# Softmax groups divided before the value product: exponentials times inverted group sums, with the values held as weights (cross-attention, 16 sequences on 8 cores)

## The chip, the cores and the metric

One Trainium2 chip, all 8 of its cores, each with 2 of the 16 sequences and with the whole weights. Nothing is exchanged between cores. The metric is the device time in microseconds of the slowest core; everything is in 32-bit floats.

## The reference

Four softmax attentions over one context share the queries and are added; the heads are 20 of 16 columns.

```
q = heads(hidden_states @ to_q_w)                       # 2 x 128 rows a core, 320 columns
h_g = softmax(q @ k_g.T / 4) @ v_g                      # for each of four groups g of context tokens:
      # text 77 tokens, object 4, others 4, image 43, each group with key and value weights of its own
out = (merge(h_txt) + merge(h_obj) + merge(h_oth) + merge(h_ip)) @ to_out_w + to_out_b + hidden_states
```

## The kernel before

The kernel is written by engine, with every wait by hand. One pass does everything for both batches b of a core. The context tokens are laid out as 77 text, 43 image, 4 object, 4 others, so the 128 tokens fill the partitions.

The 20 heads are in 5 units of four heads (UNITS), two units to a chunk c of 128 columns; the third chunk has one unit (number 4). A unit's heads lie in two strips of 32 rows, j = 0 and 1, with e = 0 and 1 inside each: queries and keys are stored so that a product over 32 rows gives one head, and products on four different strips are issued one after the other (`scores_of_both`, `scores_and_turned`, `turned_both`: 16 products each, 8 for each of two units).

Stages, in TensorE's order: 44 warm-up products; queries, turned by transposes; keys; image values; then for each unit the scores with queries on the partitions, their maxima over each group on VectorE (`maxima`, three reductions), the maxima put into spare columns of the queries and turned with them (`turn_maxima`, one for each chunk, copied by ScalarE), and the scores again, now with tokens on the partitions (`turned_score`), out of which the maxima are taken by the product itself. ScalarE makes exponentials of these (`exponentials`) into pT, tokens on partitions.

The value product (`value_half`, L358) holds a head's exponentials, 128 x 128, as weights and streams 80 columns of vbd: for each of the four groups the head's 16 value columns, zero outside the group's tokens, and a column that counts the group's tokens, from which the sums come. VectorE inverts the sums and multiplies (`normalise`, L597 and L599), GpSimd adds the four groups in two steps (`sum_groups`, L686 and L690), VectorE adds those of the last unit (`last_sum`), TensorE turns the heads (`turn_heads`), ScalarE copies them, and TensorE multiplies by the output weights (`output`, L372). The result is added to the input and the bias (`result`, L613) and stored.

Values: image values for both batches at once (86 rows), text values for each batch (77 rows), four products each (L276); the two small groups by products into four strips of 32 outputs (`small_part`, L236) and one that adds them (`small_sums`, L287). ScalarE and VectorE copy them into vbd, the image rows go there by two SyncE transfers (L203). The SyncE queue issues in order: queries, context, key weights, small keys' weights, values' weights (image first), small values' weights; then it waits for the image values, moves them (L203), and loads the output weights, the input rows and the bias.

## Time and profile before

| | us |
|---|---|
| three runs: median (lowest to highest) | 56.31 (56.25 to 56.96) |
| the profiled execution, its own time | 55.76 |
| its span, slowest core (core 2) | 54.0 |
| spans of the eight cores | 53.2 to 54.0 |
| granted TensorE clock, mean of each core | 0.988 to 1.000 |
| busy: TensorE, VectorE, ScalarE, GpSimd | 48.5, 25.7, 16.6, 13.4 |

The span is counted from a core's first instruction to its last; the own time of an execution is longer than its longest span, here by 1.76 us. The profile is of core 2. A 32-bit product is two records of matmul in the trace, and a transpose is one. Weight loads (PEld) overlap products.

### The profile page before, as it was taken

The numbers are of one execution on the slowest core, as the hardware profiler recorded it, in microseconds if no ns is written. First come the engines' busy times: TensorE is split into PE (matmuls) and PEld (weight loads), VectorE is DVE, ScalarE is ACT, GpSimd is POOL, SyncE is SP. The second block draws the span as 40 slices with busy tenths as digits, with TensorE's granted clock in tenths as the row PEclk, the third lists the DMA queues.
The fourth block names the chain that finished last, engine by engine and source line by source line (L and its number), as shares of the span: only waits on it lengthen the run. The fifth ranks groups of instructions, "written<-read, shape, count | busy, mean of one in ns | idle before, by whom it ended". The sixth has DMA issues, their size and how long they took to land.

```text
span 54.0 us, 1118 instructions; the slowest of 8 cores (53.2 to 54.0 us)
## 1 busy us (share of the span) xinstructions
PE 48.5 (90%) x452; PEld 37.2 (69%) x452; DVE 25.7 (48%) x68; ACT 16.6 (31%) x32; POOL 13.4 (25%) x23
## 2 busy tenths in 40 slices
PE   2999999579999989999999999999999988989900
PEld 2999656359999426675466549999999978765400
DVE  2910050844535960309900729953975355855330
ACT  0270003488000053030153647641641932031200
POOL 6920072048560000000000000006216074980000
PEclk9999999999999999999999999999999999999997
DMA  0499999999999999930488520000000000000033
GB/s 0 114 275 151 248 301 297 269 357 327 336 304 312 307 349 376 379 144 12 71 260 175 152 81 17 6 0 0 12 0 0 0 0 0 0 0 0 0 123 120
DMA packets 3116, 7.93 MB, mean 147 GB/s; under 512 B 466, under 2 KB 1256, under 8 KB 3112
## 3 DMA queue, kind: packets, MB, share of 16 engines
q1 hardware_dynamic: 2888, 7.70, 46.7%
q10 hardware_dynamic: 224, 0.18, 1.7%
q8 instruction: 3, 0.05, 0.4%
q14 instruction: 1, 0.01, 0.0%
HBM read 7.44 MB, written 0.33 MB: 144 GB/s over the span
## 4 chain that ended last, share of the span: by engine, by line
PE 69%; DMA 17%; SPq 3%; DVE 3%; ACT 2%; issue 1%
DMA wk<-in_wk 17%; PE ps_o L358 11%; PE ps_p L276 9%; PE ps_s L292 7%; PE ps_t L372 7%; PE ps_p L358 5%; PE ps_t L256 5%; PE ps_t L265 5%; PE ps_t L276 4%; PE ps_p L346 3%; PE ps_p L236 3%; PE ps_t L299 2%; PE ps_o L236 2%; PE ps_s L225 1%; PE ps_o L271 1%
## 5 line engine op out<-in xcount | busy, mean ns | idle before, releaser
L686 POOL TENSOR_TENSOR oh<-og 128x256 f32<-128x256 f32 x4 | 2.9, 726 | 25.8 <-DVE og L599 25.8
L588 DVE TENSOR_REDUCE q_pad<-ps_s 128x8 f32<-128x616 f32 (+1 forms) x8 | 4.9, 654 | 5.7 <-PE ps_s L292 3.9
L358 PE MATMUL ps_o<-vbd,pT 128*128 128x80 f32 x56 | 7.2, 274 | 0.0
L358 PEld LDWEIGHTS ps_o<-vbd,pT 128*128 128x128 f32 x56 | 6.8, 192 | 0.3
L379 PE MATMUL ps_s<-zeros 128*128 128x128 bf16 x44 | 4.8, 309 | 1.0 <-DVE zeros L621 1.0
L276 PE MATMUL ps_p<-wv,cc 128*86 128x320 f32 (+1 forms) x16 | 5.1, 442 | 0.2 <-ACT ks_part L534 0.2
L379 PEld LDWEIGHTS ps_s<-zeros 128*128 128x128 bf16 x44 | 4.6, 150 | 1.0 <-DVE zeros L621 1.0
L292 PEld LDWEIGHTS ps_s<-kx,qs 32*128 32x128 f32 x64 | 3.9, 186 | 1.5 <-issue 0.9
L292 PE MATMUL ps_s<-kx,qs 32*128 32x128 f32 x64 | 4.6, 283 | 0.0
L299 PE MATMUL ps_t<-qt,kx 32*128 32x128 f32 x64 | 4.6, 283 | 0.0
L708 POOL COPY wkh<-wk 128x256 f32<-128x256 f32 x4 | 3.3, 855 | 4.0 <-DMA wk<-in_wk 4.0
L372 PE MATMUL ps_t<-wo,oT 128*128 128x320 f32 (+1 forms) x12 | 4.0, 452 | 0.1
L256 PE MATMUL ps_t<-cc,wkh 128*128 128x154 f32 x24 | 3.6, 301 | 0.4 <-DVE wkh L619 0.3
L299 PEld LDWEIGHTS ps_t<-qt,kx 32*128 32x128 f32 x64 | 3.9, 186 | 0.1
L216 PE MATMUL ps_o<-xq 128*128 128x320 f32 (+1 forms) x12 | 3.8, 453 | 0.0
L521 ACT ACTIVATE pT<-ps_t 128x1024 f32<-128x1024 f32 x3 | 3.1, 1024 | 2.4 <-PE ps_t L299 2.4
L256 PEld LDWEIGHTS ps_t<-cc,wkh 128*128 128x128 f32 x24 | 3.2, 190 | 0.8 <-DVE wkh L619 0.5
L619 DVE COPY wkh<-wk 128x256 f32<-128x256 f32 x4 | 2.3, 624 | 2.4 <-DMA wk<-in_wk 2.4
L358 PE MATMUL ps_p<-vbd,pT 128*128 128x80 f32 x24 | 3.4, 278 | 0.0
L276 PEld LDWEIGHTS ps_p<-wv,cc 128*86 128x86 f32 (+1 forms) x16 | 2.2, 151 | 1.7 <-DMA wv<-in_wv 0.4
L358 PEld LDWEIGHTS ps_p<-vbd,pT 128*128 128x128 f32 x24 | 3.0, 191 | 0.2
L599 DVE TENSOR_TENSOR og<-ps_o,rz 128x256 f32<-128x256 f32 x7 | 3.0, 425 | 0.2
(88 smaller groups left out, 71.4 us busy)
## 6 DMA issues: line engine op xcount, KB each, us to landing
wks<-in_wks SPq DMA_DIRECT2D x2, 640.0 KB, 11.3
wv<-in_wv SPq DMA_DIRECT2D x2, 640.0 KB, 13.5
wvs<-in_wvs SPq DMA_DIRECT2D x2, 640.0 KB, 15.6
wk<-in_wk SPq DMA_DIRECT2D x2, 384.0 KB, 9.6
xq<-in_xq SPq DMA_DIRECT2D x2, 288.0 KB, 4.0
cc<-in_cc SPq DMA_DIRECT2D x1, 512.0 KB, 7.5
wk<-in_wk SPq DMA_DIRECT2D x2, 256.0 KB, 8.6
wo<-in_wo SPq DMA_DIRECT2D x1, 320.0 KB, 3.2
```

The source lines that it names most:

```text
L216: mm = nc.tensor.matmul(ps_o[:, b, 0:C], xq[k][:, b * S:(b + 1) * S], xq[k][:, T2:T2 + C], start=(k == 0), stop=(k == 1))
L256: nc.tensor.matmul(key_columns(c, 0, N_TXT), k_weights(0, k, c), cT[:, k, 0:B * N_TXT].rearrange("p (b t) -> p b t", b=B), start=(k == 0), ...
L276: mm = nc.tensor.matmul(to[0:keys.stop - keys.start, 0:C], cT[:, k, keys], w[:, k, :], start=(k == 0), stop=(k == KC - 1))
L292: return nc.tensor.matmul(scores_at(n)[:, j, i * S:(i + 1) * S], qs[c][strip_of(n, j), i, :], kx[strip_of(n, j), e, c, b, :], start=True, ...
L299: return nc.tensor.matmul(turned_scores(n)[:, j, i * S:(i + 1) * S], kx[rows, e, c, b, :], qt[c][rows, i, :], start=True, stop=True)
L358: mm = nc.tensor.matmul(heads_at(n, b)[:, j * 2 + e, :], pT[:, n, j, e * B + b, :], vbd[:, b, :, h * HD:(h + 1) * HD], start=True, stop=True)
L372: mm = nc.tensor.matmul(outputs_of(b), oT[0:XC[c], c, b, :], wo[0:XC[c], c, :], start=(c == 1), stop=(c == NC - 1))
L379: nc.tensor.matmul(ps_s[:, 0, 0:128], zeros[:, :], zeros[:, :], start=True, stop=True)
L521: nc.scalar.activation(pT[:, n, :, :, :].rearrange("p j n q -> p (j n q)"), turned_scores(n)[:, :, :].rearrange("p j n -> p (j n)"), ACT.E ...
L588: nc.vector.tensor_reduce(view(q_pad[:, first + g:], (STRIP, 2), (Q_B, EB), (1, 1)), src[:, :, k0:k1], AX_X, ALU.max, negate=True)
L599: nc.vector.tensor_tensor(og[:, n, heads, :, :], heads_at(n, b)[:, :, 0:G * HD].rearrange("p j (g d) -> p j g d", g=G), rz[:, n, heads, :] ...
L708: nc.gpsimd.tensor_copy(to, of).then_inc(wk_last, 1)
```

## The change

The exponentials become the streamed operand, and the division by the group sums is done on them. For each chunk, `sum_groups` multiplies pT (streamed) by sum_of, a 128 x 32 matrix that picks the groups, into a strip of 32 outputs; VectorE inverts these sums, 128 query columns (`invert_sums`); `spread_inverses` multiplies them back onto the tokens (products over 32 rows); VectorE multiplies pT by that in place (`divide`, 1024 columns). Then `heads_of` holds a head pair's values (v_pad, 128 x 32) as weights, streams the divided exponentials, and gives the heads already summed over groups and already turned, in strips of 32 outputs. The heads' transposes, the sums of groups on GpSimd and VectorE and the copies into vbd are gone.

The chunks are worked in the order 2, 1, 0, the units' scores in the order 4, 0, 3, 2, 1. The values are computed as 128 tokens at once and 118 rows in four strips; ScalarE copies them, SyncE moves them into token order, and GpSimd spreads them into v_pad. The output weights are loaded ahead, and the last chunk's are placed twice, for rows 0 to 63 and 64 to 127. The division of units 0 and 1 is split by batch (`divide_batch`, 512 columns), batch 0 of both units first, and the heads of a batch wait for their own two. The warm-up has 38 products.

Not shown below: tiles and semaphores that are declared anew; `in_slots`, which lists the three copies that lay 320 value columns into the strips; g_pad and its transposes, four in place of two, from which spread_of is copied (512 columns in place of 256); GpSimd's memsets and the copy that sets sum_of; `turn_maxima` and `maxima_out`, whose tile is now chosen by chunk.

```diff
-N_WARM = 44
+N_WARM = 38
...
+N_A = 128
+N_LEFT = B * N_TXT - N_A
+ROWS_B = TOK + B * N_IP
+UNITS_OF = ((0, 1), (2, 3), (4,))
 NU = len(UNITS)
-SCORED = (1, 0, 3, 2, 4)
+CHUNKS = (2, 1, 0)
+SCORED = (4, 0, 3, 2, 1)
+TURNED = (4, 2, 3, 0, 1)
+NORMED = (4, 2, 3, 0, 1)
+SLOTS = STRIPS * STRIP
...
...
         def scores_at(n):
-            return ps_o if n == 0 else ps_s
+            return {4: ps_s, 0: ps_o, 3: ps_s, 2: ps_t, 1: ps_t}[n]
         def turned_scores(n):
-            return ps_s if n == NU - 1 else ps_t
-                return ps_t[:, 0, b * S:(b + 1) * S]
+            return {4: ps_s, 2: ps_p, 3: ps_o, 0: ps_s, 1: ps_p}[n]
+        def maxima_at(c):
+            return {2: ps_p, 1: ps_o, 0: ps_s}[c][:, 0, :]
+        def sums_at(c):
+            return {2: ps_t, 1: ps_o, 0: ps_p}[c][:, 0, :]
+        def spread_at(n):
+            return {4: ps_t, 2: ps_o, 3: ps_s, 0: ps_o, 1: ps_p}[n]
...
-            for g in (1, 0):
+            for g in range(2):
                 sp.dma_start(wv[g][:, :, :], wv_d[g]).then_inc(w_v[g], 16)
             for g in range(2):
                 sp.dma_start(wvs[:, g, :, :], wvs_d[g]).then_inc(w_vs[g], 16)
+            for c in range(2):
+                sp.dma_start(wo[:, c, :], wo_d[0:256].rearrange("(i c d) n -> c i d n", c=2, d=HD)[c]).then_inc(w_o, 16)
+            for b in range(B):
+                sp.dma_start(wo[b * 64:b * 64 + XC[2], 2, :], wo_d[256:C]).then_inc(w_o, 16)
+            sp.wait_ge(va_out, 2)
+            sp.dma_start(v_all[0:N_A - N_TXT, 1, :], v_a[N_TXT:N_A, :]).then_inc(v_in[1], 16)
+            sp.wait_ge(vb_out, 1)
+            for b in range(B):
+                sp.dma_start(v_all[N_TXT:N_BIG, b, :], v_b[TOK + b * N_IP:TOK + (b + 1) * N_IP, :]).then_inc(v_in[b], 16)
+            sp.dma_start(v_all[N_A - N_TXT:N_TXT, 1, :], v_b[0:N_LEFT, :]).then_inc(v_in[1], 16)
             sp.wait_ge(cleared, 1)
-            sp.wait_ge(vip_out, 1)
-                sp.dma_start(vbd[N_TXT:N_BIG, b, 1, :], vip[b * N_IP:(b + 1) * N_IP, :]).then_inc(v_in, 16)
-            sp.dma_start(wo[:, 0:2, :], wo_d[0:256].rearrange("(k p) n -> p k n", p=128)).then_inc(w_o, 16)
-            sp.dma_start(wo[0:XC[2], 2, :], wo_d[256:C]).then_inc(w_o, 16)
+            sp.wait_ge(small_out, 1)
+            for b in range(B):
+                sp.dma_start(v_pad[N_BIG:S, b, :, :], v_small[b * TOK:b * TOK + N_SML, :, :]).then_inc(v_small_in[b], 16)
...
+            def values_a(steps):
                 for k in steps:
+                    mm = nc.tensor.matmul(ps_p[:, 1, 0:C], cT[:, k, 0:N_A], wv[0][:, k, :],
                                           start=(k == 0), stop=(k == KC - 1))
+                if k == KC - 1:
+                    mm.then_inc(va_done, 1)
+            def values_b(steps):
+                for k in steps:
+                    nc.tensor.matmul(ps_p[0:N_LEFT, 0, 0:C], cT[:, k, N_A:B * N_TXT], wv[0][:, k, :],
+                                     start=(k == 0), stop=(k == KC - 1))
+                    for first in range(TOK, ROWS_B, TOK):
+                        rows = slice(first, min(first + TOK, ROWS_B))
+                        tokens = slice(B * N_TXT + rows.start - TOK, B * N_TXT + rows.stop - TOK)
+                        mm = nc.tensor.matmul(ps_p[rows, 0, 0:C], cT[:, k, tokens], wv[1][:, k, :],
+                                              start=(k == 0), stop=(k == KC - 1))
+                if k == KC - 1:
+                    mm.then_inc(vb_done, 1)
...
+            def sum_groups(c):
+                for i in range(EB):
+                    for j in range(2):
+                        for n in UNITS_OF[c]:
+                            mm = nc.tensor.matmul(sums_at(c)[strip_of(n, j), 0:S], sum_of[:, i, :], pT[:, n, j, i, :],
+                                                  start=(i == 0), stop=(i == EB - 1))
+                mm.then_inc(z_done, 1)
+            def spread_inverses(c):
+                for i in range(EB):
+                    for j in range(2):
+                        for n in UNITS_OF[c]:
+                            rows = strip_of(n, j)
+                            mm = nc.tensor.matmul(spread_at(n)[:, j, i * S:(i + 1) * S], spread_of[rows, i, :],
+                                                  rz[rows, c, :], start=True, stop=True)
+                            if i == EB - 1 and j == 1:
+                                mm.then_inc(z_spread, 1)
+            def heads_of(c, b):
                 for e in range(2):
+                    for strip in range(4):
+                        n, j = UNITS_OF[c][1 - strip // 2], strip % 2
+                        first = (4 * c + strip) * STRIP
+                        mm = nc.tensor.matmul(ps_s[strip * STRIP:(strip + 1) * STRIP, b, 0:S],
+                                              v_pad[:, b, e, first:first + STRIP], pT[:, n, j, e * B + b, :],
+                                              start=(e == 0), stop=(e == 1))
+                mm.then_inc(ot_done, 1)
+            def heads_of_last():
+                for e in range(2):
+                    for b in range(B):
+                        for j in range(2):
+                            rows = slice(b * 64 + j * STRIP, b * 64 + (j + 1) * STRIP)
+                            first = (8 + j) * STRIP
+                            mm = nc.tensor.matmul(ps_p[rows, 1, 0:S], v_pad[:, b, e, first:first + STRIP],
+                                                  pT[:, NU - 1, j, e * B + b, :], start=(e == 0), stop=(e == 1))
+                mm.then_inc(ot_done, 1)
+            def output_of_last():
+                for b in range(B):
+                    rows = slice(b * 64, b * 64 + XC[2])
+                    nc.tensor.matmul(outputs_of(b), oT2[rows, :], wo[rows, 2, :], start=True, stop=False)
...
             pe.wait_ge(ks_out, 1)
             small_keys()
+            pe.wait_ge(w_v[0], 16)
+            values_a(range(1))
+            for c in range(NC):
+                pe.wait_ge(qs_out[c], 1)
             pe.wait_ge(kx_out, 2 * NC + 2)
+            scores_of_both(4, 0)
+            values_a(range(1, KC))
+            pe.wait_ge(s_max, 1)
+            turn_maxima(2)
+            scores_of_both(3, 2)
+            pe.wait_ge(va_out, 2)
             for g in range(2):
                 pe.wait_ge(w_vs[g], 16)
+                mm = small_part(g, wvs, ps_p[:, 1, :])
             mm.then_inc(vs_done, 1)
+            pe.wait_ge(w_v[1], 16)
             pe.wait_ge(m_out, 1)
+            values_b(range(KC))
             pe.wait_ge(vs_out, 1)
             pe.wait_ge(sel_set, 1)
             small_sums()
+            pe.wait_ge(s_max, 4)
+            turn_maxima(1)
+            scores_and_turned(1, 4)
+            pe.wait_ge(m_out, 2)
+            pe.wait_ge(vb_out, 1)
+            pe.wait_ge(small_out, 1)
+            turned_both(2, 3)
+            pe.wait_ge(s_max, 5)
             pe.wait_ge(t_exp, 1)
+            turn_maxima(0)
             pe.wait_ge(sums_set, 1)
+            sum_groups(2)
             pe.wait_ge(t_exp, 2)
             pe.wait_ge(m_out, 3)
+            turned_both(0, 1)
             pe.wait_ge(t_exp, 3)
+            sum_groups(1)
+            pe.wait_ge(z_inv, 1)
+            spread_inverses(2)
+            pe.wait_ge(z_inv, 2)
+            pe.wait_ge(t_exp, 4)
+            spread_inverses(1)
+            pe.wait_ge(t_exp, 5)
+            sum_groups(0)
+            pe.wait_ge(p_norm, 1)
+            for b in range(B):
+                pe.wait_ge(v_spread[b], 1)
+                pe.wait_ge(v_small_in[b], 16)
+            heads_of_last()
+            pe.wait_ge(w_o, 64)
             pe.wait_ge(ot_out, 1)
+            output_of_last()
+            pe.wait_ge(z_inv, 3)
+            pe.wait_ge(p_norm, 2)
+            spread_inverses(0)
+            pe.wait_ge(p_norm, 3)
+            for b in range(B):
+                heads_of(1, b)
+            for b in range(B):
+                pe.wait_ge(ot_out, 2 + b)
                 output(1, b)
+            for b in range(B):
+                pe.wait_ge(p_norm, 5 + 2 * b)
+                heads_of(0, b)
+            for b in range(B):
+                pe.wait_ge(ot_out, 4 + b)
                 output(0, b)
...
+            act.wait_ge(va_done, 1)
+            nc.scalar.activation(v_a[64:128, :], ps_p[64:128, 1, 0:C], ACT.Copy).then_inc(va_out, 1)
+            nc.scalar.activation(v_all[0:N_TXT, 0, :], ps_p[0:N_TXT, 1, 0:C], ACT.Copy).then_inc(va_out, 1)
+            maxima_out(2)
+            act.wait_ge(vs_done, 1)
+            nc.scalar.activation(vs_part[:, :], ps_p[:, 1, 0:C], ACT.Copy).then_inc(vs_out, 1)
+            act.wait_ge(vb_done, 1)
+            nc.scalar.activation(v_b[:, :], ps_p[0:ROWS_B, 0, 0:C], ACT.Copy).then_inc(vb_out, 1)
+            maxima_out(1)
+            exponentials(4)
+            exponentials(2)
             maxima_out(0)
+            exponentials(3)
             exponentials(0)
             exponentials(1)
+            act.wait_ge(ot_done, 1)
+            nc.scalar.activation(oT2[:, :], ps_p[:, 1, 0:S], ACT.Copy).then_inc(ot_out, 1)
+            for c in (1, 0):
+                for b in range(B):
+                    heads_out(c, b)
...
+            def invert_sums(c):
+                rows = pair_rows(c)
+                dve.wait_ge(z_done, CHUNKS.index(c) + 1)
+                nc.vector.reciprocal(rz[rows, c, :], sums_at(c)[rows, 0:S]).then_inc(z_inv, 1)
+            def divide(n):
+                dve.wait_ge(z_spread, NORMED.index(n) + 1)
+                flat = pT[:, n, :, :, :].rearrange("p j i q -> p (j i q)")
+                nc.vector.tensor_tensor(flat, flat, spread_at(n)[:, :, :].rearrange("p j n -> p (j n)"),
+                                        ALU.mult).then_inc(p_norm, 1)
...
+            def divide_batch(n, k, b):
+                if b == 0:
+                    dve.wait_ge(z_spread, NORMED.index(n) + 1)
+                part = view(pT[:, n, 0, b, :], (EB * S, 2), (B * S, 2), (1, S))
+                nc.vector.tensor_tensor(part, part, view(spread_at(n)[:, 0, b * S:], (512, 2), (B * S, 2), (1, S)),
+                                        ALU.mult).then_inc(p_norm, 1)
...
+            for to, of in in_slots(v_small, ps_p[0:B * TOK, 1, 0:C]):
+                copied = nc.vector.tensor_copy(to, of)
+            copied.then_inc(small_out, 1)
+            maxima(1)
+            invert_sums(2)
+            invert_sums(1)
+            divide(4)
+            divide(2)
+            invert_sums(0)
+            divide(3)
+            for b in range(B):
+                for k, n in enumerate(UNITS_OF[0]):
+                    divide_batch(n, k, b)
...
+            pool.wait_ge(va_out, 2)
+            for b in range(B):
+                pool.wait_ge(v_in[b], 16 * (1 + 2 * b))
+                for to, of in in_slots(v_pad[0:N_BIG, b, :, :], v_all[0:N_BIG, b, :]):
+                    copied = nc.gpsimd.tensor_copy(to, of)
+                copied.then_inc(v_spread[b], 1)
...
```

## Rows read from the trace of the kernel before

**Rows 1.** The head of the page and the engines' busy time.

```profile
span 54.0 us, 1118 instructions; the slowest of 8 cores (53.2 to 54.0 us)
PE 48.5 (90%) x452; PEld 37.2 (69%) x452; DVE 25.7 (48%) x68; ACT 16.6 (31%) x32; POOL 13.4 (25%) x23
```

**Rows 2.** Busy time by stretch, core 2; PEclk is the granted clock.

```profile
17.50:23.20 5.70, 5.49 (x42) 2.93 (x42) 2.69 (x8) 1.12 (x3) 0.00 (x0) 1.00 0.97 352
...
44.76:51.30 6.54, 6.31 (x34) 4.45 (x34) 3.62 (x10) 1.25 (x5) 2.83 (x4) 1.00 0.00 0
```

**Rows 3.** The chain that ended last, in order of time: start, length.

```profile
by line: DMA wk<-in_wk 16.6%; PE ps_o L358 10.8%; PE ps_p L276 8.8%; PE ps_s L292 7.4%; PE ps_t L372 6.9%; PE ps_p L358 5.5%; PE ps_t L256 5.3%; PE ps_t L265 4.9%; PE ps_t L276 4.3%; PE ps_p L346 3.2%; PE ps_p L236 2.6%; PE ps_t L299 2.4%; 
...
2.58 8.97 DMA wk<-in_wk
11.58 0.40 DVE wkh L619
...
21.54 0.57 PE ps_o L271 x6
...
23.25 0.31 PE ps_s L292 x2
...
24.35 2.31 PE ps_t L276 x8
...
27.71 1.21 PE ps_o L236 x16
...
33.44 1.50 PE ps_o L358 x12
34.94 0.62 PE ps_p L346 x4
...
51.26 0.49 DVE res L613
```

**Rows 4.** Busy time by stretch, core 1, before the keys.

```profile
9.00:12.00 3.00, 1.59 (x11) 1.10 (x10) 1.68 (x8) 1.78 (x5) 0.54 (x1) 1.00 1.02 312
```

**Rows 5.** Timeline, core 2: start, length, what; in brackets the idle time before.

```profile
20.23 0.77 PEld L276 LDWEIGHTS ps_p<-wv,cc 128*86 128x86 f32 x4 [0.44 <-DMA wv<-in_wv]
...
22.15 0.44 DVE L577 SCALAR_TENSOR_TENSOR kx<-ps_o,half_of,ind 128x48 f32<-128x48 f32 x2 [2.40 <-PE ps_o L271]
...
24.39 1.22 DVE L588 TENSOR_REDUCE q_pad<-ps_s 128x8 f32<-128x616 f32 x2 [1.79 <-PE ps_o L292]
...
25.53 0.21 DVE L590 TENSOR_REDUCE q_pad<-ps_s 128x16 f32<-128x64 f32 x1
```

**Rows 6.** Groups of instructions by form: busy us, mean ns, idle before.

```profile
L521 ACT ACTIVATE pT<-ps_t 128x1024 f32<-128x1024 f32 x3 | 3.1, 1024 | 2.4 <-PE ps_t L299 2.4
...
L597 DVE RECIPROCAL rz<-ps_o 128x16 f32<-128x16 f32 x7 | 1.8, 254 | 2.1 <-PE ps_o L358 2.1
...
L613 DVE TENSOR_TENSOR res<-ps_t,xb 128x320 f32<-128x320 f32 x2 | 1.0, 492 | 1.4 <-PE ps_t L372 1.3
...
L505 ACT ACTIVATE vbd<-ps_t 77x320 f32<-77x320 f32 x1 | 0.4, 433 | 3.0 <-PE ps_t L276 3.0
...
L708 POOL COPY wkh<-wk 128x256 f32<-128x256 f32 x4 | 3.3, 855 | 4.0 <-DMA wk<-in_wk 4.0
```

**Rows 7.** SyncE's queue in the timeline: start, length of the issue.

```profile
23.81 1.35 SPq L203 DMA_DIRECT2D vbd<-vip  x2
...
26.92 0.43 SPq L207 DMA_DIRECT2D bias<-in_bo  x1
```

**Rows 8.** Transfers by issuing line, with the median us from issue to landing.

```profile
wo<-in_wo SPq DMA_DIRECT2D x1, 320.0 KB, 3.2
xn<-in_xn SPq DMA_DIRECT2D x1, 320.0 KB, 7.0
bias<-in_bo SPq DMA_DIRECT2D x1, 160.0 KB, 6.8
...
wo<-in_wo SPq DMA_DIRECT2D x1, 80.0 KB, 6.8
```

More of the change, by code:

```diff
@@ L28 @@
 NC = 3
-OW = 80
 TOK = 32
@@ L122, in build @@
             sem(n) for n in ("ident_set", "g_set", "half_set", "sel_cleared", "sel_set", "cleared", "sums_set"))
+        sum_cleared = sem("sum_cleared")
+        v_spread, v_small_in = [sem(f"v_spread{b}") for b in range(B)], [sem(f"v_small_in{b}") for b in range(B)]
         q_done, q_out = [sem(f"q_done{b}") for b in range(B)], [sem(f"q_out{b}") for b in range(B)]
@@ new lines, in spread_inverses @@
+            def spread_inverses(c):
+                for i in range(EB):
+                    for j in range(2):
[5 more added lines that the diff above has]
+                                mm.then_inc(z_spread, 1)
@@ L660, in _ @@
             small_keys_out()
-            for n in SCORED[:3]:
+            for n in SCORED[:4]:
                 maxima(n)
@@ L708, in _ @@
                     nc.gpsimd.tensor_copy(to, of).then_inc(wk_last, 1)
-            for n in range(NU - 1):
-                sum_groups(n)
+            pool.wait_ge(cleared, 1)
+            pool.wait_ge(va_out, 2)
[4 more added lines that the diff above has]
+                copied.then_inc(v_spread[b], 1)
             pool.wait_ge(xn_in, 16)
```

250 lines of the change are left out of this document (53 added, 197 removed).

## The prediction

> **What bounds the kernel now.** I read the page's head first: the span is 54.0 us and TensorE is busy for 90% of it [rows 1]. The table by stage then says where that share means something: from 17.5 us on it is busy nearly throughout, at a granted clock of 1.00 [rows 2]. The chain of waits confirms it. Up to 11.58 us the chain is the transfer of the key weights, then a VectorE copy; from there it runs through TensorE almost without a break until the last addition at 51.26 us [rows 3]. So what the change does to ScalarE, VectorE, GpSimd or the queues counts only where TensorE comes to wait for it, and I price TensorE's stages first and lay the others' due times beside them.
>
> **Prices of TensorE work, from the chain.** A full-width product of 320 columns: four in 2.31 us, 0.58 each. Sixteen score products of 128 columns in four strips of 32 rows: from 23.25 to 24.35, 1.10 us, 0.069 each, against about 0.21 alone (0.58 × 128/320 = 0.23). Eight products of 320 columns into four strips of 32 outputs (L236): 1.21 us, so four run side by side in that direction also. Four transposes: 0.62. The value products of before, 80 columns with the exponentials as weights: six in 1.50 us, 0.25 each [rows 3].
>
> **The front.** Six warm-up products fewer, a wider memset and copy for the spreading rows, two more small transposes: all lie before 11.58 us, where the chain is the weights' transfer [rows 3], and the changed SyncE order leaves everything up to the key weights alone. Cost 0. The gaps of TensorE there grow by about 0.6 us; a core that worked only 1.59 of 3.00 us there kept the clock at 1.00 [rows 4], so I price no slower clock. If the cover were gone, the front would pay for the two transposes and the longer copy, some 0.5 us.
>
> **Up to the first scores.** Before, TensorE does four products of the image values (4 × 0.58 = 2.3 us) around the small keys (0.57), and the first scores start at 23.25 [rows 3]. The small keys' copies on VectorE (0.44 us from 22.15) come before the scores may start [rows 5]. After, the small keys go first, at about 20.3; their products with fill take about 0.75 us, the copies run from 21.1 to 21.55, one value product lies beside them (its weights landed by 20.23, as the wait before the first value product shows [rows 5], and they are now first in that queue place). Scores start at 21.65: **1.6 us earlier**. Three value products are only moved behind the scores, and are counted next.
>
> **From the first scores to the last product.** TensorE's list after, in us:
> - 5 double score stages × 1.10 = 5.5, as before; 3 turns of the maxima × 0.62 = 1.86, as before.
> - Values: three full products 1.73; small parts 1.21; sixteen narrow ones (the second value matrix in four strips) 2 × 1.21 = 2.42; the small sums 0.54.
> - Group sums (outputs in strips of 32): 16 products 1.10 twice; the last chunk's eight are only two abreast, 4 × 0.21 + 0.2 fill = 1.05.
> - Spreading of the inverses (32-row strips, as the scores): 1.05 + 1.10 + 1.10 = 3.25.
> - Heads: eight for the last chunk 0.6, and 2 × 1.10.
> - Output: the last chunk's two now lie in different halves of the rows, 0.58 for both; the other four 2.32.
>
> The sum is 25.5. Removed are forty value products (40 × 0.217 = 8.7, L358 having 16% of the span in the chain), six transposes of heads, and eight of twelve full value products.
>
> **Where TensorE waits for others.** Followed through with VectorE and ScalarE durations [rows 5, 6]: scores of unit 1 end at 32.3, their maxima take 1.22 + 0.21 = 1.43 us, so the turn of chunk 0 starts at 33.85, and TensorE waits 0.45. The value copies on ScalarE (0.43 each) are done by 25.5 and by 30.5, before their waits. Exponentials (1.02 each) of units 4, 2, 3, 0, 1 end at 33.4, 34.5, 36.2, 37.6 and 38.6; each sum starts at or after these. VectorE's new chain: a division is 1024 elements from PSUM and SBUF; the addition of 320 elements takes 0.492 us and the reduction of 64 takes 0.215, so an element costs 1.08 ns, 1024 of them 1.25 us and 512 of them 0.70. The trace shows no reciprocal of 128 elements: 16 take 0.254 us. At the least it goes like another pass, 0.28 us; at the most in proportion, 8 × 0.254 = 2.0 us. I take 1.0: the 64-element reduction's 0.215 leaves 0.148 fixed, so 16 elements cost 0.106, 6.6 ns each, and 128 of them 0.85 more.
> By this, the inverse of chunk 1 ends at 38.8, just when TensorE is through with the spreading of chunk 2; the division of unit 2 ends at 41.3, the inverse of chunk 0 at 42.3 and the division of unit 3 at 43.55. TensorE is ready for the spreading of chunk 0 at 42.65, for the heads of chunk 1 at 43.75. So VectorE runs some 0.3 us ahead, and a cheap reciprocal would gain only 0.2. The divisions by batch end at 45.2 for batch 0 and 46.6 for batch 1, heads of chunk 0 are due at 46.1: covered too. Two hand-overs stay open: oT2 on ScalarE (0.4 with latencies) and the last oT copy (0.4).
> 25.5 + 0.45 + 0.4 + 0.4 + 0.15 of latencies = 26.9 us; before, the same stretch is 23.25 to 51.26, 28.0 us. **1.1 us less.**
>
> **The values' path.** SyncE and GpSimd now build v_pad. vb is copied out at 30.5; three transfers and, from 32.4, two of the small rows. Before, two such transfers are issued at 23.81, the 80 KB piece behind them landed 6.8 us after its issue, xn 7.0 [rows 7, 8]. GpSimd spreads with six copies of 64 to 128 elements, 256 of which take 0.86 us: 1.2 us a batch at most [rows 6]. The trace has no landing for the value transfers themselves; its neighbours have 3.2 us (wo, 320 KB, right behind them) to 7.0. With these the last value piece, issued at 31.8, lands between 35.0 and 38.8, the spread ends by 40.0, and the small rows, issued by 33.0, are in between 36.2 and 40.0. The heads of the last chunk are due at 41.05. I take 5 us, the middle, and it costs nothing; so does 7.0, by 1 us. xn and bias are issued at 34 and land by 41, their two additions end by 43, due at 48: hidden.
>
> **Sum.** Span 54.0 − 1.6 − 1.1 = 51.3. The profiled execution took 55.76 us, 1.76 outside the span: 53.1. It lies 0.55 under the median of the three runs, 56.31, which less 2.7 gives 53.6; as a cheap reciprocal or a quick value path can only take a little off this, I say **53.5 us**.
>
> **Rivals.**
> 1. Weight loads show in the narrow products. For: L236 took 1.21 us for what two widths of 0.58 would do in 1.16 [rows 3], so a little of the loads remains there, and with 128 columns instead of 320 there is less streaming over each load. Against: the same row shows most of it hidden. At 0.1 us per group of four: 80 narrow products after the scores (40 in sums, 40 in heads) make 20 groups, +2.0, less 0.3 of slack: 55.2 us. Chance 0.15.
> The Trainium skill (TensorE: Matmul & The Clock Gate, Part 3, the mechanism) says that a weight load overlaps matmuls in flight only when its row group differs; strips of outputs all share their rows. By that rule the sum would be the one of this rival or more.
> 2. The other side: strips of outputs hardly run abreast at 128 columns. Place: sums and heads; point of decision: the 2.7 us are gone at 0.034 us more for each of the 80, that is at 0.103 instead of 0.069. At 0.12, half-way to the 0.217 of the value products in the trace, it is +4.0: 57.4 us, slower. Against it is L236, which ran at full rate. Chance 0.12.
> 3. The hand-over of values is late: GpSimd's last copy or the small rows, at landings of 9.9 us (from the first such issue at 23.81 to the last landing before, bias at 26.92 + 6.8), reach 42.9: +1.5, 55.0 us. Chance 0.08.
> 4. The stretch before the scores does not shrink, because the small keys' copies come later than I have it: 1.0 us of 1.6 lost, 54.5. Chance 0.05; the change then does half of what it says.
> My forecast, with 52.2 to 54.7, has 0.60.
>
> The range 52.0 to 56.4 takes in all but rival 2 and what nobody priced. A measurement of this kernel tells about 2% (1.1 us) from no change: faster than 55.2 is 0.70 (forecast, most of 3 and 4, a part of 1), within 2% 0.15, slower 0.15.
>
> **What would show it.** Right: scores first at about 21.6; TensorE in the middle without breaks over 0.5 us; a sum or heads stage of sixteen at 1.1 us; reciprocals near 1.0 us; last addition at about 48.5. Wrong: stages of sixteen at 1.5 us or more (rivals 1, 2); a wait of heads for GpSimd or a DMA (3); VectorE without idle time from 38 to 46 with TensorE waiting for each division, which would mean that divisions or reciprocals cost more than I took; a granted clock below 1.

## The result, and the profile after

| us | before, same chip | changed |
|---|---|---|
| runs: median (lowest to highest) | 56.36 (56.25 to 56.96) | 54.36 (53.06 to 58.02) |
| the profiled execution, own time | 55.76 | 53.06 |
| its span, slowest core | 54.0 | 51.3 |
| median core (before: executions beside e1 to e4, on another chip) | 54.1 | 50.7 |

The ratio is 0.939, interval 0.928 to 0.951: where no core loses its clock, the change makes the kernel about 6% faster. In some executions the cores of one die run at a lower clock, whatever the kernel; the ratios leave those and other slow executions out, so a median of all runs can lie higher than its ratio says, and some kernels below have no ratio. Of the changed kernel the ratio leaves out 55.65 and 58.02, in which no die but one core (0.961) and two cores (0.932, 0.939) ran lower; over all four executions the medians are only 3.5% apart. The experiments from e1 on come back to this. For a comparison without it I use the *median core*: the median span over the cores of all executions whose mean granted clock was at least 0.985.

The page after (head, busy times, one queue, the chain's shares):

```profile
span 51.3 us, 1426 instructions; the slowest of 8 cores (50.5 to 51.3 us)
PE 45.4 (89%) x618; PEld 33.2 (65%) x618; DVE 26.5 (52%) x56; ACT 15.6 (31%) x29; POOL 9.1 (18%) x22
...
q8 instruction: 5, 0.08, 0.6%
...
PE 38%; DMA 37%; SPq 13%; DVE 4%; issue 2%; ACT 1%
```

TensorE still sets the end, at 89% beside 90% [rows 1], but with 3.1 us less work in 166 more matmul records. The q8 line (the page of before has 3 packets, 0.05 MB there) is a small one to remember.

The chain of the changed kernel, core 3, in order of time (start, length). A product is two records, so L393 x16 are the eight group sums of chunk 2 and x32 the sixteen of chunk 1, and L412 x32 are the heads of both batches:

```profile
7.99 18.81 DMA wvs<-in_wvs
...
26.84 0.74 PE ps_p L271 x8
...
29.74 0.68 PE ps_p L330 x2
30.42 0.59 PE ps_o L386 x4
...
34.22 1.00 PE ps_t L393 x16
...
36.31 1.01 PE ps_o L393 x32
37.33 1.09 PE ps_t L402 x16
...
42.75 0.30 PE ps_o L402
...
43.85 1.01 PE ps_s L412 x32
44.86 1.31 PE ps_t L433 x4
46.17 1.01 PE ps_s L412 x32
47.18 1.32 PE ps_t L433 x4
...
48.52 0.49 DVE res L659
```

The forty value products of before, 0.25 us each in the row of the chain [rows 3], have become stages of sixteen at 1.01 us, 0.063 a product; the eight of chunk 2, on two strips only, take 1.00. The last addition starts at 48.52 instead of 51.26.

The timeline of the same core, for what the other engines hand over (start, length; in brackets the idle time before and what ended it):

```profile
20.70 0.44 DVE L620 SCALAR_TENSOR_TENSOR kx<-ps_o,half_of,spread_of 128x48 f32<-128x48 f32 x2 [1.30 <-PE ps_o L306]
21.26 0.22 PEld L335 LDWEIGHTS ps_s<-kx,qs 32*128 32x128 f32 x2 [0.47 <-issue]
...
26.84 0.74 PE L271 MATMUL ps_p<-wvs,cS 128*32 128x320 f32 x8 [0.35 <-DMA wvs<-in_wvs]
...
33.56 0.66 PE L386 MATMUL ps_s<-ident,q_pad 128*128 128x128 f32 x4 [0.55 <-DVE q_pad L633]
...
37.39 0.96 DVE L640 RECIPROCAL rz<-ps_o 128x128 f32<-128x128 f32 x1 [1.19 <-PE ps_o L393]
38.08 0.71 POOL L748 COPY v_pad<-v_all 120x128 f32<-120x128 f32 x3 [1.94 <-DMA v_all<-v_b]
38.46 1.22 DVE L645 TENSOR_TENSOR pT<-pT,ps_t 128x1024 f32<-128x1024 f32 x1
...
40.15 0.86 PE L393 MATMUL ps_p<-pT,sum_of 128*32 128x128 f32 x24 [0.21 <-issue]
41.08 0.96 DVE L640 RECIPROCAL rz<-ps_p 128x128 f32<-128x128 f32 x1 [0.23 <-PE ps_p L393]
41.94 0.81 PE L430 MATMUL ps_t<-wo,oT 64*128 64x320 f32 x4 [0.50 <-ACT oT L602]
...
46.10 0.81 PEld L412 LDWEIGHTS ps_s<-pT,v_pad 128*32 128x32 f32 x32 [0.44 <-DVE pT L653]
```

Scores start at 21.26, two microseconds before those of the old kernel. TensorE's waits are: 0.35 for the small values' weights, 0.55 for maxima, 0.21 with no releaser ("issue") in the middle of the chunk 0 sums, and 0.50 for oT2 (the last chunk's turned heads, copied by ScalarE). The 0.44 before the last heads is idle time of the weight loads alone: the output products ahead of them run until 46.17. The first and the third wait nobody had priced.

### The profile page after: what moved, and what is told of

The parts are those of the page before. It is cut to its first block, busy times and chain, and to the rows that moved or that the text cites. A ratio compares the mean times of both kernels' runs of the same rounds, so it can differ in the third digit from the quotient of the medians.

```text
span 51.3 us, 1426 instructions; the slowest of 8 cores (50.5 to 51.3 us)
## 1 busy us (share of the span) xinstructions
PE 45.4 (89%) x618; PEld 33.2 (65%) x618; DVE 26.5 (52%) x56; ACT 15.6 (31%) x29; POOL 9.1 (18%) x22
## 4 chain that ended last, share of the span: by engine, by line
PE 38%; DMA 37%; SPq 13%; DVE 4%; issue 2%; ACT 1%
DMA wvs<-in_wvs 37%; PE ps_t L433 5%; PE ps_o L402 4%; PE ps_s L412 4%; PE ps_p L318 4%; SPq L224 2%; SPq L222 2%; SPq L220 2%; DVE q_pad L631 2%; PE ps_p L393 2%; PE ps_t L402 2%; PE ps_s L342 2%; PE ps_t L335 2%; PE ps_o L393 2%; PE ps_t L393 2%
## 5 line engine op out<-in xcount | busy, mean ns | idle before, releaser
L251 PEld LDWEIGHTS ps_o<-xq 128*128 128x128 f32 (+1 forms) x12 | 2.6, 237 | 1.9 <-issue 1.5
L631 DVE TENSOR_REDUCE q_pad<-ps_s 128x8 f32<-128x616 f32 (+1 forms) x4 | 2.4, 654 | 2.1 <-PE ps_o L335 1.3
L291 PEld LDWEIGHTS ps_t<-cc,wkh 128*128 128x128 f32 x24 | 3.2, 190 | 0.1
L631 DVE TENSOR_REDUCE q_pad<-ps_t 128x8 f32<-128x616 f32 (+1 forms) x4 | 2.4, 652 | 1.0 <-PE ps_t L335 1.0
L612 DVE SCALAR_TENSOR_TENSOR kx<-ps_t,half_of,spread_of 128x240 f32<-128x240 f32 x6 | 2.3, 461 | 1.1 <-PE ps_t L300 1.1
L300 PE MATMUL ps_t<-cc,wkh 128*128 128x96 f32 x24 | 2.8, 274 | 0.0
L556 ACT ACTIVATE wkh<-wk 128x256 f32<-128x256 f32 x4 | 2.5, 664 | 1.0 <-DMA wk<-in_wk 1.0
L300 PEld LDWEIGHTS ps_t<-cc,wkh 128*128 128x128 f32 x24 | 2.8, 192 | 0.0
L433 PE MATMUL ps_t<-wo,oT 128*128 128x320 f32 x8 | 2.7, 458 | 0.0
L311 PE MATMUL ps_p<-wv,cc 128*128 128x320 f32 x8 | 2.7, 456 | 0.0
L566 ACT ACTIVATE pT<-ps_s 128x1024 f32<-128x1024 f32 x2 | 2.0, 1025 | 1.1 <-PE ps_p L342 0.6
## 6 DMA issues: line engine op xcount, KB each, us to landing
wvs<-in_wvs SPq DMA_DIRECT2D x2, 640.0 KB, 17.7
```

The costliest lines, as they stand in the source:

```text
L251: mm = nc.tensor.matmul(ps_o[:, b, 0:C], xq[k][:, b * S:(b + 1) * S], xq[k][:, T2:T2 + C], start=(k == 0), stop=(k == 1))
L291: nc.tensor.matmul(key_columns(c, 0, N_TXT), k_weights(0, k, c), cT[:, k, 0:B * N_TXT].rearrange("p (b t) -> p b t", b=B), start=(k == 0), ...
L300: mm = nc.tensor.matmul(key_columns(c, N_TXT, WIDE), k_weights(1, k, c), keys, start=(k == 0), stop=(k == KC - 1))
L311: mm = nc.tensor.matmul(ps_p[:, 1, 0:C], cT[:, k, 0:N_A], wv[0][:, k, :], start=(k == 0), stop=(k == KC - 1))
L433: mm = nc.tensor.matmul(outputs_of(b), oT[:, c, b, :], wo[:, c, :], start=False, stop=(c == 0))
L556: nc.scalar.activation(to, of, ACT.Copy).then_inc(wk_upper, 1)
```

## The experiments

The changed kernel's median core is 50.7 us. One kernel changes one thing unless said.

**e4: the strips issued one strip after the other.** Is the gain really that narrow products run side by side?

```diff
-                for i in range(EB):
+                for n in UNITS_OF[c]:
                     for j in range(2):
-                        for n in UNITS_OF[c]:
+                        for i in range(EB):
                             mm = nc.tensor.matmul(sums_at(c)...
```

> The changed kernel with the products of the group sums issued strip by strip: four products into the same 32 outputs, then four into the next, the same products in all. Theory (the low price comes from neighbours that lie on different strips): a stage of sixteen goes from 1.0 us to about 3.4, one of eight from 1.0 to 1.7, together up to 5.5 us more on TensorE, of which less than 0.5 is hidden; the span 4 to 5.5 us longer. Rival (the order of issue does not matter, small weights are cheap by themselves): within 0.3 us.

Measured: median 56.54, ratio to before 0.998 (0.994 to 1.002), median core 53.9: +3.2 us. Its chain, core 2:

```profile
34.16 1.46 PE ps_t L393 x16
...
36.72 2.39 PE ps_o L393 x32
```

and the sums of chunk 0 in its timeline:

```profile
41.27 2.13 PE L393 MATMUL ps_p<-pT,sum_of 128*32 128x128 f32 x29
...
43.45 0.27 PE L393 MATMUL ps_p<-pT,sum_of 128*32 128x128 f32 x1
```

The same products take 1.46 and 2.39 us where the changed kernel has 1.00 and 1.01; the sums of chunk 0 take 2.45 (41.27 to 43.72) where they take 1.08 without a break (core 2 of e10, below). That is 0.46, 1.38 and 1.37, together the 3.2 us. So the order in which the group sums are issued is alone worth the whole gain. The sixteen of chunk 1, strip after strip, cost 0.149 each, less than the 0.21 I had taken, hence +3.2 and not 4 or more. In e4 neighbours share both the strip and the outputs to which they add, and no run here tells these two apart; but the eight sums of chunk 2, which alternate between two strips, take 0.125 each and not 0.063, so the number of strips counts.

**e2: all four products of the values ahead of the scores.**

```diff
-            values_a(range(1))
+            values_a(range(KC))
...
-            values_a(range(1, KC))
```

> The changed kernel with all four products of the first values ahead of the first scores, as four value products stood there in the kernel before. Theory (the scores' early start is worth its 1.6 us because VectorE's maxima then lie beside value products): scores start 1.7 us later, at 23.0, TensorE then has nothing to put beside the first maxima and waits about 1.3 us: the span is 1.0 to 1.5 us longer. Rival: the order does not matter, the same products are only moved: within 0.2 us.

Measured: no ratio; median core 52.2, +1.5. On core 2:

```profile
24.91 0.66 PE L386 MATMUL ps_p<-ident,q_pad 128*128 128x128 f32 x4 [1.44 <-DVE q_pad L632]
```

The three products no longer lie beside the first maxima, and TensorE waits 1.44 us for these maxima. The gain ahead of the scores is real only because that gap existed to take the products in.

**e3: the division of units 0 and 1 not split by batch.**

```diff
-                pe.wait_ge(p_norm, 5 + 2 * b)
+                pe.wait_ge(p_norm, 5)
...
-            for b in range(B):
-                for k, n in enumerate(UNITS_OF[0]):
-                    divide_batch(n, k, b)
+            for n in UNITS_OF[0]:
+                divide(n)
```

> The changed kernel with units 0 and 1 divided as wholes (two operations of 1024 elements, not four of 512), and the heads of chunk 0 waiting for both. Theory (TensorE and VectorE are level there): divisions end at 43.9 + 2 x 1.22 = 46.3, heads of batch 0 start at 46.35 instead of 46.17: 0.1 to 0.25 us longer. Rival (the split by batch is what makes the tail work): 0.7 us or more longer.

Measured: no ratio; median core 51.1, +0.4. On core 6:

```profile
45.13 0.81 PEld L412 LDWEIGHTS ps_s<-pT,v_pad 128*32 128x32 f32 x32 [0.65 <-DVE pT L645]
```

The weight loads of the last heads stand 0.65 instead of 0.44, and from the first output product to these heads it is 1.49 us (43.65 to 45.14 here) instead of 1.27 (44.83 to 46.10). The split by batch is worth some 0.2 us at this place, as expected. The +0.4 is more than that; the rest is not placed, but two of the eight cores of this profile also have the "issue" wait of which e1 tells.

**e5: a second reciprocal of 128 ahead of that of chunk 0.**

```diff
             divide(2)
+            nc.vector.reciprocal(spare[:, :], rz[:, 1, :])
             invert_sums(0)
```

> The changed kernel with one reciprocal of 128 elements more on VectorE, ahead of the inverse of chunk 0 (its result is not used). Theory of the prediction (VectorE only some 0.3 us ahead of TensorE there): 0.95 us more on VectorE moves the spreading of chunk 0, the divisions and the heads by 0.6 to 0.95 us. Rival: the chain has more slack, under 0.3 us.

Measured: ratio 0.947 (0.938 to 0.956), median core 51.0: +0.3. VectorE and TensorE of core 5:

```profile
41.47 0.89 DVE L641 RECIPROCAL rz<-ps_p 128x128 f32<-128x128 f32 x1
42.42 0.37 PE L403 MATMUL ps_o<-rz,spread_of 32*128 32x128 f32 x1 [0.25 <-DVE rz L641]
```

0.95 us of extra work costs 0.25 to 0.3, so about 0.7 was spare, not the 0.3 of the prediction; what was expected of e5, 0.6 us or more, did not come. The changed kernel's timeline says the same: the reciprocal that starts at 41.08 ends at 42.04, and the spreading (42.75 in the chain) starts 0.7 later.

**e7: four more spreads on GpSimd before the last one.** Four spare tiles are filled for batch 1, none for batch 0.

```diff
                 pool.wait_ge(v_in[b], 16 * (1 + 2 * b))
+                for more in spare[b]:
+                    for to, of in in_slots(more[0:N_BIG, :, :], v_all[0:N_BIG, b, :]):
+                        nc.gpsimd.tensor_copy(to, of)
```

> The changed kernel with twelve more copies on GpSimd ahead of those of batch 1 (into tiles that nobody reads): its values are spread 4 x 0.71 = 2.8 us later, at about 41.6 instead of 38.8. Theory: the heads of the last chunk wait for them from 40.9, so that there are some 2.1 us of slack and the span is 0.3 to 0.9 us longer. Rival (the path of the values has no part in the end, as the order can take up the delay): within 0.2 us.

Measured: no ratio; median core 51.6, +0.9. Core 3:

```profile
38.33 2.65 POOL L750 COPY spare<-v_all 120x128 f32<-120x128 f32 x12 [2.00 <-DMA v_all<-v_b]
40.93 0.71 POOL L752 COPY v_pad<-v_all 120x128 f32<-120x128 f32 x3
41.89 0.65 PE L424 MATMUL ps_p<-pT,v_pad 128*32 128x128 f32 x16 [0.99 <-POOL v_pad L752]
```

2.65 us more cost 0.99 on TensorE: the values' path had some 1.7 us to spare here; the prediction had 1 us at least (due 41.05, done by 40.0 or before).

**e1: the output weights' four transfers behind the first value transfer.** The small values' weights came late in the changed kernel; the transfers now issued behind them share the same engines.

```diff
-            for c in range(2):
-                sp.dma_start(wo[:, c, :], wo_d[0:256]...
-            for b in range(B):
-                sp.dma_start(wo[b * 64:b * 64 + XC[2], 2, :], wo_d[256:C]).then_inc(w_o, 16)
             sp.wait_ge(va_out, 2)
             sp.dma_start(v_all[0:N_A - N_TXT, 1, :], v_a[N_TXT:N_A, :]).then_inc(v_in[1], 16)
+            for c in range(2):
+                sp.dma_start(wo[:, c, :], wo_d[0:256]...
+            for b in range(B):
+                sp.dma_start(wo[b * 64:b * 64 + XC[2], 2, :], wo_d[256:C]).then_inc(w_o, 16)
```

> The changed kernel with the four transfers of the output weights issued behind the first value transfer instead of ahead of it. Theory: those transfers share the engines with the small value weights and make them land late (26.8 us against some 24.4 before), and TensorE waits 0.35 us for them; without them the second small part follows the first at once and the span is 0.2 to 0.4 us shorter. Rival: the weights land late because the value weights were swapped, or the wait is hidden by the later wait for the maxima; then the landing or the span stays as it is.

Measured: no ratio; median core 50.8, so nothing gained. TensorE no longer waits for wvs on any of the eight cores, which in the changed kernel's profile one core did (0.35) and in that of a2 two (0.24, 0.42). But another wait stands on four cores: 0.60, 1.70, 1.94 and 0.87 us on cores 0, 4, 5 and 6. Core 5, timeline:

```profile
41.75 0.86 PE L393 MATMUL ps_p<-pT,sum_of 128*32 128x128 f32 x24 [1.94 <-issue]
```

It is the "issue" wait of the changed kernel's core 3, always behind the same eight records of the last sums. As the changed kernel has it too (0.72 on one core of a2), it is not shown that moving the weights made it longer. No semaphore is waited for there: the exponentials and sum_of were waited for ahead of the first product. What does come at that time is a packet of the queue named instruction. With windows of 0.25 us, that packet lies at 37.75 to 38.0 on core 3 of the changed kernel, where TensorE resumes at 40.15:

```profile
q8 instruction: 1, 0.02, 23.3%
```

On core 5 of e1 it lies at 39.25 to 39.5, and TensorE resumes at 41.75; on core 4 of e1 at 38.75 to 39.0, and 41.18; on core 5 of the changed kernel at 37.5 to 37.75, and 40.15. So TensorE resumes 2.15 to 2.65 us after the packet, all four times. On core 2 of e1 it came at 37.25 to 37.5, in time, and there is no wait. The other kept profiles agree: with those of a2, e2, e3, e5 and e7 there are 15 waits of over 0.1 us behind these eight records, each ending 2.2 to 2.8 us after the third packet of q8. The program's matmul records grew from 452 to 618, and its instruction packets from 3 to 5; by these times one of them is wanted for records that TensorE reaches at about 39.6, and it comes among the input rows, the bias and the value pieces.

What such a wait does to the clock shows on the same core, by stretch (PE, PEld, DVE, ACT, POOL busy, granted clock, DMA share, GB/s):

```profile
40.00:42.00 2.00, 0.25 (x9) 0.25 (x13) 0.73 (x1) 0.00 (x0) 1.68 (x2) 1.00 0.00 0
43.00:44.00 1.00, 0.51 (x6) 0.49 (x4) 1.00 (x2) 0.28 (x1) 0.00 (x0) 0.78 0.00 0
44.00:46.00 2.00, 2.00 (x24) 1.14 (x26) 0.72 (x1) 0.00 (x0) 0.00 (x0) 0.50 0.03 8
46.00:48.00 2.00, 2.00 (x53) 1.55 (x49) 0.95 (x2) 0.28 (x1) 0.00 (x0) 0.76 0.00 0
```

TensorE worked 0.25 of 2.00 us, and within 43 to 44 the granted clock fell to 0.50, which is the level of 1.2 GHz, until it came back within 46 to 48. That core's span is 54.4 us, 3.7 over the median core; 1.94 of it is the wait, and the clock is what else sets this core apart.

**a2: the changed kernel again**, with six executions, beside e9, e10 and e11.

> The changed kernel itself once more, beside the next three. Theory: its cores differ by a wait of 0 to 1.9 us of TensorE at one fixed instruction, the fifth product of the sums of chunk 0, that no semaphore explains, so that its slowest core lies 0.5 to 1.5 us above the median of its cores, and in about half of the runs one core has a stretch at half clock. Rival: the first results were by chance; the slowest core is within 0.7 us of the median and no single core drops below a mean clock of 0.98.

Measured: ratio 0.957 (0.947 to 0.967), which rests on two of the six executions; 53.69 to 57.78, median 56.27 against 56.62 of the kernel before on the same chip. So over all executions the change is hardly seen here. The median core of an execution is 50.65 to 51.5, the slowest 51.9 to 56.0. Single cores at a mean clock of 0.934 to 0.969, six in all, stand in four of the six executions. The metric takes the slowest of eight cores, so a wait that most cores do not have still sets it.

**e6: 44 warm-up products instead of 38.**

```diff
-N_WARM = 38
+N_WARM = 44
```

> The changed kernel with 44 warm-up products, as before. Theory: the front is bound by the key weights' transfer, so 0.6 us more of warm-up changes the span by less than 0.2 us. Rival: TensorE's front is on the path, 0.3 to 0.6 us longer.

Measured: median 53.30 (53.10 to 53.62), ratio 0.943 (0.938 to 0.948), median core 50.8. The six products are off the path, and of 32 cores (four executions of eight) none had a mean clock under 0.99. Two things can have to do with it. The first is what the profile of e5, with 38 warm-up products, has on core 3, by stretch:

```profile
9.00:10.00 1.00, 0.63 (x6) 0.42 (x4) 1.00 (x5) 0.00 (x0) 0.00 (x0) 1.00 1.01 327
10.00:11.00 1.00, 0.21 (x2) 0.00 (x0) 0.21 (x3) 0.15 (x1) 0.00 (x0) 1.00 1.00 350
11.00:12.00 1.00, 0.35 (x1) 0.38 (x2) 0.08 (x1) 1.00 (x3) 0.06 (x1) 0.83 0.99 311
12.00:15.00 3.00, 3.00 (x13) 3.00 (x13) 1.61 (x4) 1.78 (x4) 2.10 (x3) 0.50 0.98 297
15.00:16.00 1.00, 1.00 (x9) 1.00 (x8) 0.62 (x1) 0.00 (x0) 1.00 (x2) 0.96 1.05 364
```

With 1.19 us of work in 9 to 12, the clock stood at 0.50 from 12 to 15, and that core's span is 52.8 against 51.1 or so of the others. On core 3 of e3 the clock was 0.50 from 13 to 16, after 1.52 us of work in 10 to 13. In the prediction's row 1.59 of 3.00 kept the clock at 1.00 [rows 4], and so did 1.39 of 3.00 (9 to 12) on core 7 of the changed kernel.

The second is the packet. With 44 warm-up products, and nothing else changed, it comes at 34.0 to 35.1 us on all eight cores, where the changed kernel has it at 34.4 to 38.0, and no core waits behind the eight records. Core 2, in the window 34.0 to 34.25:

```profile
q8 instruction: 1, 0.02, 21.9%
```

The input rows are still issued at 33.3 to 34.3 here, about as the packet comes. So six products more in front were enough to bring the packet early; e6 does not tell which of the two, the packet or the fuller 9 to 12 us, took the low clocks away.

**e9 and e10: the input rows and the bias behind the first value transfer; e10 has 44 warm-up products too.** If the instruction packet meets these 480 KB, moving them 7 us ahead should remove the wait.

```diff
             sp.dma_start(v_all[0:N_A - N_TXT, 1, :], v_a[N_TXT:N_A, :]).then_inc(v_in[1], 16)
+            sp.dma_start(xn[:, :, :], xn_d).then_inc(xn_in, 16)
+            sp.dma_start(bias[:, :], bo_d.partition_broadcast(128)).then_inc(bias_in, 16)
...
-            sp.dma_start(xn[:, :, :], xn_d).then_inc(xn_in, 16)
-            sp.dma_start(bias[:, :], bo_d.partition_broadcast(128)).then_inc(bias_in, 16)
```

> The changed kernel with the transfers of the input rows and the bias issued right behind the first value transfer (25 us) instead of last (34 us). Theory: the wait at the fifth product of the sums of chunk 0 is a load of further instructions (the changed kernel has five such loads, the one before three) that comes late when it meets these two transfers at 35 to 40 us; with an idle queue at that time the wait goes on all cores, the median core stays at 50.7 and the slowest core comes within 0.7 us of it. Rival (the load is late by itself, or meets the value transfers): waits of 0.5 to 1.9 us stay on some cores.

> As the one with the early input, and 44 warm-up products instead of 38. Theory: the fewer warm-up products leave TensorE longer idle between 10 and 12 us, and the half clock behind that (11.8 to 15.3 us on one core of an earlier run) goes with them: no core with a mean clock between 0.90 and 0.98, at an unchanged median span of 50.7 to 50.8. Rival (drops come from the wait at the sums of chunk 0 alone, or have nothing to do with the warm-up): as many with 44 as with 38.

Measured: e9 53.33 (52.86 to 54.40), ratio 0.943 (0.937 to 0.950); e10 **53.05** (52.98 to 53.83), ratio 0.943 (0.936 to 0.949), on a chip where the changed kernel had 56.27 and the one before 56.62. Neither profile has an issue wait on any core; the packet comes at 34.0 to 36.1 us in e9 and at 34.0 to 34.7 in e10. Core 2 of e10, the sums of chunk 0 without a break:

```profile
39.78 1.08 PE L393 MATMUL ps_p<-pT,sum_of 128*32 128x128 f32 x32
```

and the packet, in the window 34.5 to 34.75:

```profile
q8 instruction: 1, 0.02, 28.5%
```

The median core is no faster (50.6 to 51.05 in e9); what is gone is the tail. The slowest core of an execution is 51.1 to 52.0 in e10, and none of its 48 cores is under 0.985; e9 has one of 48, at 0.968, and a2 six beside the two of a die. As e9 still has 38 warm-up products, most of the tail goes with the transfers' place alone. e10 has the lowest median, but e6 (53.30, on another chip), e9 and e10 all have the ratio 0.943, and e6 changes a single number: these runs do not separate the three.

**e11: the output weights moved back as well, 44 warm-up products.**

> As the last one, and the four transfers of the output weights also behind the first value transfer. Theory: the small value weights land a microsecond earlier, which saves the 0.3 us on the cores that waited for them, the slowest first: slowest core 0.1 to 0.3 us lower, the median the same. Rival: the more crowded queue at 25 to 30 us makes the value transfers late, 0.3 us or more longer.

Measured: no ratio, 54.42 (53.04 to 56.07); slowest cores 51.3 to 54.3. Core 1:

```profile
41.14 0.71 POOL L748 COPY v_pad<-v_all 120x128 f32<-120x128 f32 x3 [1.73 <-DMA v_all<-v_b]
42.10 0.64 PE L423 MATMUL ps_p<-pT,v_pad 128*32 128x128 f32 x16 [1.91 <-POOL v_pad L748]
```

On cores 0 and 1 of this profile (1.75 and 1.91 us) the last value pieces now queue behind 960 KB of weights, rows and bias and the hand-over is late, the mechanism of the prediction's rival 3, made real. Two of 48 cores were at 0.968 in spite of 44 warm-up products, so their number alone does not decide that clock.

**e8: as e1, and the last chunk's heads ahead of the sums of chunk 0.** The 0.50 before L430 looked like something to cover.

```diff
             pe.wait_ge(t_exp, 5)
+            pe.wait_ge(p_norm, 1)
+            for b in range(B):
+                pe.wait_ge(v_spread[b], 1)
+                pe.wait_ge(v_small_in[b], 16)
+            heads_of_last()
             sum_groups(0)
-            pe.wait_ge(p_norm, 1)
-            for b in range(B):
-                pe.wait_ge(v_spread[b], 1)
-                pe.wait_ge(v_small_in[b], 16)
-            heads_of_last()
```

> A candidate: the output weights behind the first value transfer, and the heads of the last chunk ahead of the sums of chunk 0, so that ScalarE's copy of them lies beside these sums. Theory: of the changed kernel's waits the 0.35 us for the small value weights and the 0.5 us ahead of the last chunk's output go, less what the later sums of chunk 0 push back: 0.5 to 0.8 us shorter than the changed kernel, ratio to the kernel before about 0.93. Rival: the values or the division of the last chunk are not ready that early and TensorE waits there instead: no shorter than with the late output weights alone.

Measured: ratio 0.947 (0.941 to 0.954), median core 51.1: +0.4 (and +0.3 on e1) where 0.5 to 0.8 less was expected. Core 2:

```profile
39.82 0.65 PE L423 MATMUL ps_p<-pT,v_pad 128*32 128x128 f32 x16 [0.21 <-issue]
...
42.43 0.37 PE L402 MATMUL ps_o<-rz,spread_of 32*128 32x128 f32 x1 [0.35 <-DVE rz L640]
```

The 0.50 became 0.35 for the reciprocal of chunk 0 and 0.21 ahead of the heads: the sums come later, and so does VectorE's chain behind them. The rest of the 0.4 is not placed.

## Why the prediction was right, and where it was not

**The total.** 53.1 us was worked out for the profiled execution, and 53.06 was measured; the span came out at 51.3 as forecast. That agreement is partly luck: scores started 0.4 us earlier than priced, and the stretch from there to the last addition took 27.26 us instead of 26.9, 0.36 more. On that core 0.35 and 0.21 us are the two waits nobody priced, while the 0.4 priced for the last copy of oT did not come (TensorE has no wait there); the median core, mostly without the two, is 0.6 faster. The 53.5 us named for the median of the executions was 54.36, with two of the four near 53.1 and two at 55.65 and 58.02, for the reason under the failed steps.

**Narrow products.** The central price, 0.069 us each, held: 0.063, for sums and heads alike, and the spreading took 1.09 for chunk 2 and 1.10 for chunk 0 (42.75 to 43.85), where 1.05 and 1.10 were priced. Rivals 1 and 2 are out. e4 shows why one could have feared them: issued strip by strip the same products cost 0.149.
The Trainium skill's rule (TensorE: Matmul & The Clock Gate, Part 3, the mechanism), that a weight load overlaps products in flight only when its row group differs, does not hold for this pattern: strips of outputs share all their rows, and sixteen ran in 1.01 us, faster than the 1.10 I had priced. The same section of the Trainium skill also lets a load into the background weight buffer go ahead; that would fit the 1.01 us, but no view here shows the buffer.

**The front and the first scores.** Cost 0 of the front held for the median core (e6). The first scores came 2.0 us earlier, not 1.6; e2 shows that the moved products are paid for by the wait for maxima that they fill.

**VectorE.** Reciprocal 0.96 (1.0 taken), division 1.22 (1.25), of a batch 0.68 (0.70). The step that was mis-sized is VectorE's lead before the spreading of chunk 0: 0.3 us in the text, 0.7 by e5 and by the timeline.
The Trainium skill (VectorE: DVE Perf Modes, the fixed hardware budget) led to an estimate of 1.2 us from its repeat count of 8; the trace has 0.96, so by this case it is 7.5 ns an element with what is fixed counted in, and 6.3 ns from the difference to the 0.254 us of 16 elements [rows 6].

**The values.** Rival 3 did not happen in the changed kernel, and e7 puts the slack at 1.7 us; e11 shows that 960 KB ahead of the pieces use it up.

**The failed steps.** "I price no slower clock", and "TensorE in the middle without breaks over 0.5 us", which is true of the profiled execution and not of the kernel. A wait of up to 2 us, by its times for the kernel's own instructions, and then 1.2 GHz for 2 us or more, put the profiled execution of e1 at 56.20. No trace was kept of the changed kernel's executions at 55.65 and 58.02, the second above the top of my range, 56.4; their low clocks on single cores, and a2's six such cores against one in e9, speak for the same cause. I had counted products, not what it costs to bring a program with a third more of them to the engine. Also missing: the small values' weights landed 16.5 to 17.7 us after their issue instead of 15.6 to 16.2, a wait of 0.35 us on one core (0.24 and 0.42 on two of a2). A part of it comes from the four output weight transfers issued behind them: with these moved back it was 15.8 to 16.5 us in e8 and 15.8 to 17.0 in e11, but 15.4 to 17.5 in e1.

**Left open.** Why the half clock at 12 us comes to some cores and not to others with about as little work before it; why the packet is late on one core and not on its neighbour, beyond that the transfers beside it matter (e9) and that six products more in front do as much (e6); and whether the half clock behind a late packet makes up all of the tail.

## What to carry to other kernels

When products become narrow, issue them over four strips in turn, one product each, and price such a product at little more than a quarter of one alone (0.063 us beside some 0.21): here that order alone decided between 6% and nothing. Then look beyond the slowest core of one profile: read the "issue" waits that stand at a fixed instruction on every core, find the instruction packets in the DMA rows, and keep large transfers away from them, or move the place in the program at which they are wanted (e9, e6). Compare the medians of all executions too: a wait that comes on one core in eight can eat a gain that every profile shows (a2). Work moved off an engine is a gain only up to the next hand-over: e8 and e11 each removed a real wait and got another in its place.

## What the runs showed of the hardware

- Instructions are loaded while the kernel runs: 5 packets, 0.08 MB for 618 matmul records and as many weight loads. Where TensorE stood still behind a fixed record, it went on 2.2 to 2.8 us after a packet (15 waits). The same packet came at 34.4 to 38.0 us in the changed kernel and at up to 39.3 in e1, at 34.0 to 36.1 with the input rows and the bias moved away (e9), and at 34.0 to 35.1 with them in place and six warm-up products more (e6).
- After a stretch with 0.25 us of TensorE work in 2.00 the granted clock was 0.50 from 44 to 46; after 1.19 us in three, 0.50 from 12 to 15 (e5), and after 1.52 in three, 0.50 from 13 to 16 (e3); but 1.39 in three kept it at 1.00 on core 7 of the changed kernel. A core that had it ended 1.8 us later (e5), or 1.8 besides its wait (e1).
- Sixteen products of 128 columns into four strips of 32 outputs take 1.01 us in turn over the strips and 2.39 us strip after strip (e4); eight on two strips take 1.00 and 1.46.
- A 32-bit reciprocal of 128 columns takes 0.96 us, a multiplication of 1024 with one operand in PSUM 1.22.
- A transfer issued earlier can be made later by those issued behind it: the small values' weights landed 16.5 to 17.7 us after issue with the output weights behind them, and 15.8 to 16.5 (e8) or 15.8 to 17.0 (e11) with these moved back.
